# Query features as zero-padded 64-row products, a regrouping of the strips, and new orders on every engine

## The diff under test

The 32-row query product of one strip becomes a 64-row product of two strips, with a weight matrix `Rq2` in which the rows of the other strip are zero. With that, half `w` no longer holds strips 2w and 2w+1, but the strips w and w+2, and the key strips, the exponentials and the scaling follow (`w::2` in place of `2 * w:2 * w + 2`). `Rq` and `own` share space with an output buffer. The orders of the calls on all five engines are new, and some waits stand elsewhere; the sum of the zero products goes from 401 to 366. In the transfer queue the last refill `rows(3)` stands behind `store(G[2])` and ahead of `strips(G[10])`, where it stood behind the latter. The diff, with the long lists of calls cut:

```diff
@@ -67,8 +67,7 @@
         blk = sb("blk", [P, 4, P])
         rrep = sb("rrep", [P, MF])
-        own = sb("own", [P, P])
-        Rq = sb("Rq", [P, P])
+        Rq2 = sb("Rq2", [P, 2, P])
         Rk = sb("Rk", [P, P])
         gains = sb("gains", [P, 5])
@@ -189,6 +188,7 @@
         hqT = [sb(f"hqT_{i}", [P, NB, P], BF16) for i in range(2)]
         X4 = [sb(f"X4_{i}", [P, 2, P]) for i in range(2)]
+        Rq, own = X4[0][:, 0, :], X4[0][:, 1, :]
         FP = pb("FP", 1024)
@@ -238,7 +238,7 @@
                 for x in range(2):
                     for w in range(2):
-                        r = 32 * (2 * w + x)
+                        r = 32 * (2 * x + w)
                         sp.dma_start(cz[g.p][64 * x:64 * x + 32, w, :], cT[r:r + 32, 256 * g.k:256 * g.k + 256])\
                             .then_inc(s(f"cz{g.p}"), 16)
@@ -279,14 +279,14 @@
             sp.dma_start(wffn[:, 2, :], w_down).then_inc(s("f_in"), 16)
             sp.wait_ge(s("kXz"), 2)
-            strips(G[0]); strips(G[1]); load(G[2]); spread(G[0]); strips(G[2]); spread(G[1]); strips(G[3])
-            load(G[3]); strips(G[4]); load(G[4]); strips(G[5]); load(G[5]); strips(G[6]); spread(G[2])
-            rows(2); strips(G[7]); spread(G[3]); load(G[6]); load(G[7]); strips(G[8]); spread(G[4])
-            load(G[8]); store(G[0]); strips(G[9]); store(G[1]); load(G[9]); spread(G[5]); spread(G[6])
-            strips(G[10]); rows(3); store(G[2]); load(G[10]); spread(G[7]); strips(G[11]); store(G[3])
-            load(G[11]); strips(G[12]); store(G[4]); load(G[12]); spread(G[8]); strips(G[13]); store(G[5])
-            spread(G[9]); load(G[13]); strips(G[14]); load(G[14]); spread(G[10]); store(G[6]); strips(G[15])
-            load(G[15]); spread(G[11]); store(G[7]); spread(G[12]); store(G[8]); spread(G[13]); store(G[9])
+            strips(G[0]); strips(G[1]); spread(G[0]); spread(G[1]); strips(G[2]); load(G[2]); strips(G[3])
+            load(G[3]); strips(G[4]); load(G[4]); strips(G[5]); spread(G[2]); load(G[5]); rows(2)
+            strips(G[6]); spread(G[3]); load(G[6]); strips(G[7]); spread(G[4]); load(G[7]); store(G[0])
+            load(G[8]); strips(G[8]); spread(G[5]); store(G[1]); strips(G[9]); spread(G[6]); load(G[9])
+            store(G[2]); rows(3); strips(G[10]); spread(G[7]); store(G[3]); load(G[10]); load(G[11])
+            strips(G[11]); spread(G[8]); store(G[4]); load(G[12]); strips(G[12]); spread(G[9]); store(G[5])
+            load(G[13]); strips(G[13]); spread(G[10]); store(G[6]); strips(G[14]); load(G[14]); spread(G[11])
+            store(G[7]); load(G[15]); strips(G[15]); spread(G[12]); store(G[8]); spread(G[13]); store(G[9])
             spread(G[14]); store(G[10]); spread(G[15]); store(G[11]); store(G[12]); store(G[13])
             store(G[14]); store(G[15])
@@ -374,7 +374,7 @@
                     at(pool, s("fe"), g.k * 4 + 4)
                 for t in range(2):
-                    f = ft[:, t, 2 * w:2 * w + 2, :]
+                    f = ft[:, t, w::2, :]
                     pool.tensor_scalar(f, f, EPS_K, 1.0, ALU.add, ALU.mult).then_inc(s("ftp"), 1)
@@ -387,6 +387,7 @@
                 at(pool, s("att"), g.k * 4 + 4)
+                at(pool, s("X2"), g.k)
                 pool.tensor_tensor(X1[:, :, :], attA[:, :, :].rearrange("p (u h) d -> p u (h d)", u=2),
                                    xall[:, 2 * g.k % 16:2 * g.k % 16 + 2, :], ALU.add).then_inc(s("X1"), 1)
@@ -433,8 +434,10 @@
                 if u == 0:
                     at(pool, s("Gs"), g.k * 2 + 1)
+                    at(pool, s("zr"), g.k * 2 + 1)
                 elif u == 1:
                     at(pool, s("Gs"), g.k * 2 + 2)
+                    at(pool, s("zr"), g.k * 2 + 2)
                 z = Zn[u].rearrange("p (h m) -> p h m", m=64)
                 pool.tensor_tensor(z, z, Gs[u][:, :].unsqueeze(2).to_broadcast([P, H, 64]), ALU.mult).then_inc(s("zn"), 1)
@@ -552,7 +556,6 @@
                 at(act, s("nbA"), g.k // 4 + 1)
-                at(act, s("tA"), g.k)
                 for u in range(2):
                     t = 2 * g.k + u
@@ -586,6 +589,7 @@
             def values1(g):
+                at(act, s("oB"), g.k * 2 - 2)
                 at(act, s("pKV"), g.k + 1)
                 for h in range(2):
@@ -610,8 +614,8 @@
                     at(act, s("f"), g.k * 2 + 2)
                 f = FP[:, :].rearrange("p (i t n) -> p t i n", i=2, t=2)
-                act.activation(ft[:, 0, 2 * w:2 * w + 2, :], f[:, 0], ACT.Exp).then_inc(s("fe"), 1)
-                act.activation(ft[:, 1, 2 * w:2 * w + 2, :], f[:, 1], ACT.Exp, bias=nkst[:, 0:1]).then_inc(s("fe"), 1)
+                act.activation(ft[:, 0, w::2, :], f[:, 0], ACT.Exp).then_inc(s("fe"), 1)
+                act.activation(ft[:, 1, w::2, :], f[:, 1], ACT.Exp, bias=nkst[:, 0:1]).then_inc(s("fe"), 1)
             def shift_rows(g):
@@ -832,6 +837,8 @@
                 v.wait_ge(s("dve_setup"), chain[0])
+            for r in range(4):
+                v.memset(Rq2[32 * r:32 * r + 32, 1 - r % 2, :], 0.0).then_inc(s("Rk"), 1)
             for t in kX:
                 v.memset(t[:, 0:4, :, :], 0.0).then_inc(s("kXz"), 1)
@@ -840,6 +847,8 @@
                                         own[:, :].rearrange("p (h m) -> p h m", m=MF), S1,
                                         rrep[:, :].unsqueeze(1).to_broadcast([P, 4, MF]), ALU.mult, ALU.mult))
+            for r in range(4):
+                v.tensor_copy(Rq2[32 * r:32 * r + 32, r % 2, :], Rq[32 * r:32 * r + 32, :]).then_inc(s("Rk"), 1)
             for r in (0, 64):
                 v.tensor_copy(Rk[r:r + 32, :], Rq[r:r + 32, :]).then_inc(s("Rk"), 1)
@@ -1209,6 +1218,7 @@
                 if u == 0:
                     at(v, s("hx0"), g.k * 5 + 3)
+                    at(v, s("out"), g.k * 2 - 1)
                 elif u == 1:
                     at(v, s("hx1"), g.k * 5 + 3)
@@ -1226,145 +1236,146 @@
             v.wait_ge(s("cst"), 12)
-            weights_sum(); chunk_A(1); gate_reduce(0); weights_rows(); weights_scale(); weights_round(0)
-            gate_reduce(1); gate_mean(); weights_round(1); gate_rows(); weights_round(2); weights_factors()
-            causal(G[0], 0); causal(G[0], 1); causal(G[0], 2); causal(G[0], 3); attend0(G[0]); attend0_den(G[0])
...
+            weights_sum(); chunk_A(1); weights_rows(); weights_scale(); weights_round(0); gate_reduce(0)
+            gate_reduce(1); gate_mean(); causal(G[0], 0); causal(G[0], 1); causal(G[0], 2); causal(G[0], 3)
+            attend0(G[0]); attend0_den(G[0]); attend0_rec(G[0]); attend0_num(G[0]); gate_rows(); stB(G[0]); mvB(G[0])
...
+            second(G[1], 0); quant_clip(G[0]); largest(G[2], 0); less(G[2], 0); quant_rec(G[0]); chunk_A(2)
+            quant_rec(G[4]); less(G[6], 0); chunk_A(3); ffn_out(G[3], 0); token_mix(G[7]); largest(G[6], 1)
...
@@ -1400,7 +1411,7 @@
             pe.wait_ge(s("cmin"), 4)
             mm(MA[:, 0:1], onesm[0:1, :], cmin1[:, :], start=True, stop=True).then_inc(s("cminP"), 1)
-            pe.wait_ge(s("Rk"), 4)
+            pe.wait_ge(s("Rk"), 12)
             pe.wait_ge(s("wk_in"), 48)
             pe.wait_ge(s("wv2"), 2)
@@ -1468,8 +1479,8 @@
             def features(g, w):
                 for x in range(2):
-                    r = 32 * (2 * w + x)
-                    mm(FP[:, 512 * x:512 * x + 256], Rq[r:r + 32, :], qT[r:r + 32, :], start=True, stop=True)
+                    mm(FP[:, 512 * x:512 * x + 256], Rq2[64 * x:64 * x + 64, w, :], qT[64 * x:64 * x + 64, :],
+                       start=True, stop=True)
                 if w == 0:
                     at(pe, s(f"cz{g.p}"), g.half * 128 + 128)
@@ -1495,6 +1506,9 @@
                 if u == 0:
                     at(pe, s("vals"), g.k * 2 + 2)
+                    at(pe, s("WT"), g.k * 4 + 2)
+                elif u == 1:
+                    at(pe, s("WT"), g.k * 4 + 4)
                 for q in range(8):
                     for j in range(2):
@@ -1541,7 +1555,6 @@
                 if u == 0:
                     at(pe, s("QT"), g.k + 1)
-                    at(pe, s("kX"), g.k * 4 + 4)
                 for hh in range(2):
                     for j in range(2):
@@ -1558,9 +1571,7 @@
             def turn1(g, t):
-                if t == 0:
-                    at(pe, s("E"), g.k * 2 + 1)
-                elif t == 2:
+                if t == 2:
                     at(pe, s("E"), g.k * 2 + 2)
                 turn(E1[t // 2], t % 2, "t1")
@@ -1604,8 +1615,6 @@
             def project(g):
-
-                at(pe, s("oT"), g.k + 1)
                 for u in range(2):
                     last = mm(MC[:, 256 + P * u:256 + P * u + P], oT[:, P * u:P * u + P], wpr[:, :], start=True, stop=True)
                 last.then_inc(s("pr"), 1)
-            rows_T(G[0]); values(G[0]); gate_sums(0); weights_rows(); weights_total(); zeros(12, TP, 1)
-            pe.wait_ge(s("kTs"), 1); features(G[0], 0); zeros(18, TP, 1)
...
```

(114 more changed lines are left out.)

1029 lines of the change are left out of this document (460 added, 569 removed).

## The computation

```python
def _layernorm(x, axis=-1, eps=1e-05):
    m, v = jnp.mean(x, axis=axis, keepdims=True), jnp.var(x, axis=axis, keepdims=True)
    return (x - m) / jnp.sqrt(v + eps)

# x, ctx: (64, 64, 128) f32; 16 heads of 8
def L0_xattn(query, key, value, random_features):        # performer, causal, m = 32 features
    q, k, v = split_heads(query), split_heads(key), split_heads(value)
    q, k = q * 128 ** -0.25, k * 128 ** -0.25
    proj_q, proj_k = q @ random_features, k @ random_features      # (8 x 32)
    h_q, h_k = -0.5 * sum(q * q), -0.5 * sum(k * k)
    q_prime = 32 ** -0.5 * (exp(h_q + (proj_q - h_q)) + 1e-4)
    k_prime = 32 ** -0.5 * (exp(h_k + (proj_k - max(h_k))) + 1e-4)
    # for each position t: S += k_t v_t^T, Z += k_t; out_t = (q_t S) / (q_t Z)

def L0_ffn(x):       # x_prev: x moved by one position
    xr, xk = mu_r * x + (1 - mu_r) * x_prev, mu_k * x + (1 - mu_k) * x_prev
    return sigmoid(xr @ W_r.T) * (square(relu(xk @ W_k.T)) @ W_v.T)

def L1_xattn(ctx, x):
    attn = softmax(q(x) k(ctx)^T * 8 ** -0.5)
    gate = 0.5 * mean_of(ctx @ w_la) + 0.5 * max_of(ctx @ w_la)
    attn2 = softmax(gate * attn)
    return ((w * attn2 + (1 - w) * attn) @ v) @ w_proj + b_proj

def L1_ffn(x):       # weights ternary, activations rounded to 8 bits
    return bitlinear(silu(bitlinear(x, w_gate)) * bitlinear(x, w_up), w_down)

x = x + tanh(g_xattn[0]) * L0_xattn(_layernorm(x), ctx, ctx, random_features)
x = x + tanh(g_ffn[0]) * L0_ffn(_layernorm(x))
x = x + tanh(g_xattn[1]) * L1_xattn(ctx, _layernorm(x))
x = x + tanh(g_ffn[1]) * L1_ffn(_layernorm(x))
```

## Baseline

| | us |
|---|---|
| median of 3 runs | 500.12 |
| lowest and highest run | 500.04, 507.09 |
| profiled execution, time / span | 502.34 / 500.4 |
| TensorE busy (share of the span) | 447.7 (89%) |
| TensorE weight loads | 329.6 (66%) |
| VectorE busy | 407.0 (81%) |
| ScalarE busy | 348.2 (70%) |
| GpSimd busy | 341.4 (68%) |
| mean granted clock of TensorE | 0.975 |
| VectorE's statistics of the last refill of x, wait for the transfer | 3.4 |

### One profiled run, no edit

How to read it: one execution, slowest core, us unless ns; L and a number is a source line. 1 busy time by engine, 2 the same in 40 slices (tenths; PEclk the granted TensorE clock), 3 DMA queues, 4 the chain that set the end, 5 groups by cost and what they waited for, 6 DMA issues and landing times.

```text
span 500.4 us, 18610 instructions
## 1 busy us (share of the span) xinstructions
PE 447.7 (89%) x7642; PEld 329.6 (66%) x7670; DVE 407.0 (81%) x1208; ACT 348.2 (70%) x735; POOL 341.4 (68%) x548
## 2 busy tenths in 40 slices
PE   3698989899999999879899999999999999888887
PEld 3157767586758677666667666767777776665776
DVE  6577648677989899865989799889889899899785
ACT  2342547766888787845688778878788877786663
POOL 6115355778786886854876969685979877787821
PEclk9979999999999999975999999999999999999999
DMA  6821101012101120020011110101100000000000
GB/s 187 216 66 30 48 22 36 22 37 59 37 25 29 33 56 8 18 65 24 21 42 35 36 30 26 40 22 29 35 2 19 3 19 8 13 17 1 12 12 24
DMA packets 33013, 18.28 MB, mean 37 GB/s; under 512 B 5281, under 2 KB 32801, under 8 KB 32929
## 3 DMA queue, kind: packets, MB, share of 16 engines
q1 hardware_dynamic: 32352, 17.07, 13.0%
q10 hardware_dynamic: 576, 0.02, 0.1%
HBM read 9.74 MB, written 2.10 MB: 24 GB/s over the span
## 4 chain that ended last, share of the span: by engine, by line
PE 35%; POOL 23%; DVE 20%; ACT 9%; issue 5%; DMA 4%; SPq 3%; POOLq 0%; ACTq 0%; DVEq 0%
PE MC L1579 6%; POOL call L421 5%; PE TP L1556 5%; POOL call L439 3%; POOL ft L378 3%; PE SP L1547 3%; PE FP L1472 2%; PE MA L1501 2%; PE FP L1476 2%; DVE WT L1030 2%; DVE mx L1073 2%; SPq L251 2%; DMA call<-in_ctx 2%; DVE call L1084 2%; POOL kX L384 2%
## 5 line engine op out<-in xcount | busy, mean ns | idle before, releaser
L1556 PE MATMUL TP<-ident,call 128*128 128x128 f32 x512 | 77.5, 283 | 3.8 <-POOL call L439 2.0
L1579 PEld LDWEIGHTS MC<-Vc,ET 128*64 128x64 f32 x2048 | 65.9, 139 | 16.9 <-issue 9.4
L1579 PE MATMUL MC<-Vc,ET 128*64 128x25 f32 x2048 | 72.2, 219 | 3.2 <-DVE X L1225 1.6
L1556 PEld LDWEIGHTS TP<-ident,call 128*128 128x128 f32 x512 | 56.8, 143 | 24.7 <-issue 10.2
L378 POOL TENSOR_SCALAR ft<-ft 128x512 f32<-128x512 f32 x64 | 39.8, 621 | 32.4 <-ACT ft L614 27.9
L439 POOL TENSOR_TENSOR call<-call,Gs 128x1024 f32<-128x1024 f32 x32 | 60.9, 1902 | 1.2
L421 POOL TENSOR_TENSOR call<-call,rsh 128x1024 f32<-128x1024 f32 x32 | 60.9, 1902 | 0.6
L679 ACT ACTIVATE ET<-TP 128x512 f32<-128x512 f32 x64 | 37.0, 594 | 16.9 <-PE TP L1556 16.6
L1073 DVE TENSOR_REDUCE mx<-SP 128x16 f32<-128x1024 f32 x32 | 38.9, 1215 | 11.2 <-PE SP L1547 11.2
L1030 DVE TENSOR_TENSOR WT<-FP,mask 128x512 f32<-128x512 f32 x64 | 42.0, 678 | 3.4 <-PE FP L1489 3.3
L666 ACT ACTIVATE ET<-TP 128x512 f32<-128x512 f32 x64 | 37.1, 595 | 10.3 <-PE TP L1556 10.1
(11 more groups left out here) (219 smaller groups left out, 1100.6 us busy)
## 6 DMA issues: line engine op xcount, KB each, us to landing
Cd<-in_ctx SPq DMA_DIRECT2D x32, 128.0 KB, 2.8
call<-in_ctx SPq DMA_DIRECT2D x4, 512.0 KB, 7.9
xall<-in_x SPq DMA_DIRECT2D x4, 512.0 KB, 4.4
cz<-cT SPq DMA_DIRECT2D x64, 32.0 KB, 1.8
cz<-csq SPq DMA_DIRECT2D x64, 32.0 KB, 1.9
kX<-kT SPq DMA_DIRECT2D x128, 8.0 KB
out_x<-X SPq DMA_DIRECT2D x16, 128.0 KB, 2.0
ffn<-in_L_ffn_w_gate SPq DMA_DIRECT2D x1, 256.0 KB, 4.6
```

Of the source, the lines that this page charges most:

```text
L1556: last = pe.transpose(TP[:, c:c + P], src[:, c:c + P], ident[:, :])
L1579: last = mm(MC[64 * j:64 * j + 64, c + 32 * q:c + 32 * q + 25], weights[:, q, 64 * j:64 * j + 64], Vc[g.p][:, 2 * u + j, q, 0:25], start=T ...
```

## Measured

Faster: a run takes 4.3% less time than it did.

The changed kernel took 480.06 us (median; 479.25 to 481.28), against 500.67 us beside it: a ratio of 0.957, 95% interval 0.950 to 0.964. The forecast was 491.5 us with a range of 483 to 502. Executions of one kernel differ with the clock that TensorE was granted (31 of the old kernel ran from 496.49 us at 0.990 to 506.88 us at 0.963), and the ratios given here leave out the executions that a low clock made more than 1.5% longer than the fastest, so that a ratio can differ from the quotient of two medians.

What follows compares the result with a forecast made beforehand. The prediction took TensorE to bound the steady part. It counted 7 to 8 us won of the 9.3 us at the late refill and 1 us from the start and end orders: 500.1 less 8.5 gives about 491.5 us, range 483 to 502.

Steps and rivals of the forecast that it cites:

- the 64-row query product: Query product padded from 32 to 64 rows: its 22.9 us busy time should stay, within about 1 us.
- The extra memsets and copies: In the start: these, with the extra waits, were to cost some tenths of a microsecond.
- the late refill: Near 210 us: moving `rows(3)` ahead of the strips wins 7 to 8 us of 9.3 in wait and clock.
- the queue's order alone: Transfer queue near 210 us: the new order puts the refill ahead of the strips, about 5 us earlier.
- the new orders around the start and the end may add 1 us: Start and end of the kernel: the new orders there may gain a further 1 us.
- The steady part: Between 100 and 200 us: TensorE bounds it, busy 93.98 of 100 us; the new products hardly take work out.

## Review

### Why the prediction was wrong, and which step failed

The measured outcome is 480.06 us, 20.6 us below the old kernel's 500.67. Its main cause is the new orders of the calls, taken together, with the waits and zero products that were placed with them: with only the query products set back to 32 rows in the changed kernel 481.11 us were measured, 19.9 us below the old kernel's 500.99 beside it, so that the products are worth some 1.05 us there. With the last refill of x put back behind the strips in the changed kernel it took 486.26 us, so that this one place in the transfer order is worth 6.2 us of the 19.9. That leaves 20.6 - 6.2 - 1.05 = 13.4 us to the rest of the orders. This remainder is worked out, on the footing that the parts add, and not measured by an edit of its own; which of the orders make it stays open.

Right: the 64-row query product costs what the 32-row one did. Its busy time was 22.9 us before and 22.5 after, and 22.4 with 32 rows in the changed kernel. The extra memsets and copies, some tenths of a microsecond in the forecast, did not show: with the new products alone in the old kernel the first mask of group 0 came at 44.99 us, and at 44.96 without them.

Right in its mechanism, too large in its size: the forecast said that the late refill opens a hole near 215 to 240 us, that this hole costs a wait and a slow clock, and that 7 to 8 us come back. With this refill alone moved ahead in the old kernel the wait of 3.4 us and the slow stretch from about 223 to 237 us were gone, and 495.37 us were measured against 500.99: 5.6 us. Put back late in the changed kernel, it brought a wait of 5.2 us on VectorE and 5.07 us of idle TensorE. The clock part is real: with the refill left late and 34 zero products put into TensorE's two holes, the three groups after group 5 took 84.9 us in place of 89.7 in the traces, with a wait of 3.6 us still there; the measured times gave a ratio of 0.994 (0.990 to 0.998), about 3 us. Lost clock was worth less here than its count: 14 us less at half the clock, 7 us of TensorE's time, came to 4.8 us in the traces. The forecast had missed that the slow clock came in two stretches, and that the first, at 213 us, began before the refill's wait and stays when the refill is moved. It also gave the early refill to the queue's order alone. With the whole new transfer order in the old kernel the refill was issued at 223.88 us, where the old kernel had 214.18 and the work around it was some 10 us further ahead, and VectorE waited 4.4 us for it: the refill stands behind the store of group 2, which is issued at 205.17 us in the changed kernel and was at 214.81 in the old one. The engines' orders had to bring that store forward.

The step that failed: "the new orders around the start and the end may add 1 us". The term was mis-sized: the other orders made about 13.4 us. The start of VectorE's first row maximum over the scores of each group serves as a milestone, and the milestones of the two traces put the start up to group 5 at 6.5 us less (row maximum of group 5 at 190.3 us in place of 196.8) and the end at 1.5 us less. And around the hole the groups 5 to 8 went from 89.7 to 76.5 us, 13.2 us less, of which the refill explains 8.2 in the old kernel's trace (81.5 with it alone) and 6.5 in the changed kernel's (83.0 with it late); 5 to 6.7 us of that stretch are again the other orders. The slow clock at 213 us is not what makes them: in an old kernel with the refill ahead, that hole filled with zero products, the new products and a later rounding of two weights the stretch ran at the full clock and still took 80.6 us. The forecast looked for one repaired wait, priced it, and gave everything else 1 us, though every engine's order was new.

What the orders do can be seen in the waits. VectorE's row maximum waited 11.2 us for TensorE's scores before, and 1.6 after; GpSimd's scaling of the features waited 27.9 us for ScalarE before, and 4.7 after. Of the 11.2 us, 6.9 lie in groups 5 to 8, and moving the refill alone left 2.0 of these. The 27.9 us stayed when the refill was moved (27.9) and fell with the orders under the old products too (4.2), but GpSimd was busy for 68% of the span and its idle time need not cost anything. The lines of the pages, before and after:

```profile
L1073 DVE TENSOR_REDUCE mx<-SP 128x16 f32<-128x1024 f32 x32 | 38.9, 1215 | 11.2 <-PE SP L1547 11.2
L378 POOL TENSOR_SCALAR ft<-ft 128x512 f32<-128x512 f32 x64 | 39.8, 621 | 32.4 <-ACT ft L614 27.9
```

```profile
L1082 DVE TENSOR_REDUCE mx<-SP 128x16 f32<-128x1024 f32 x32 | 38.8, 1212 | 1.7 <-PE SP L1560 1.6
L378 POOL TENSOR_SCALAR ft<-ft 128x512 f32<-128x512 f32 x64 | 40.0, 625 | 9.5 <-ACT ft L618 4.7
```

The feature products of groups 4 to 8 come 11 to 17 us later in the changed kernel (group 5: 133.0 in place of 116.5 us) while the row maxima of the same groups come earlier: TensorE no longer runs ahead with the first stage of a group while later stages wait. That this is what shortens the start is argued from the two traces, and not shown by a run. The clock is not what shortens it: from 20 to 60 us the changed kernel had a lower mean clock than the old one (0.83 against 0.91), and from 60 to 190 us both had 1.00.

Neither of the two parts that were tried gave the start's gain by itself. With the rounding of two weights moved later on VectorE alone the kernel took 505.41 us (ratio 1.005, 1.001 to 1.009), with the new transfer order alone 504.78 us (1.010, 1.007 to 1.013), against 501.07 us for the old kernel beside them: in both the row maximum of group 0 came near 81 us in place of 74.9. With both the rounding and the new products, beside the refill and 14 zero products, it came at 84.9 us and the kernel took 499.90. With the old start joined to the new rest the kernel took 499.93 us, but the seam had opened a hole of its own (TensorE busy for 2.68 us between 210 and 220 us), so this says nothing on the start. Groups 5 to 8 took 77.6 us behind that seam, near the changed kernel's 76.5. It stays open which of the new orders shorten the start; the two orders that were moved alone, a piece of VectorE's and the queue's, lengthened it.

The steady part was judged rightly: from group 8 to group 15 the old kernel took 168.2 us and the new one 168.5. All the gain lies outside it. The new products did take 0.6 to 0.8 us out of it (168.2 to 167.4 in the old orders, 169.1 to 168.5 in the new ones); the new orders gave as much back.

### What to carry to other kernels

Compare two versions of a pipelined kernel by a milestone in every group: it tells at once which stretch the gain came from, and it would have shown that the steady part had nothing to give while the start and the one hole had 20 us. When all orders change together, don't price the one wait that can be seen and give the rest nothing: leave the range open to the side of the start and the drain. And a piece of one engine's order may be no part that can be taken out: a later rounding on VectorE alone and the new transfer order alone made this kernel slower by 0.5% and 1.0%, 2.5 and 5 us, though both belong to a set of orders that gained.

### What the runs showed of the hardware

A 64-row product on TensorE is cheaper behind another 64-row product than behind a 32-row one: the same key product took 376 ns in the mean behind the 64-row query products, and 428 ns behind 32-row ones in the kernel that differs in nothing else, 3.3 us over 128 instructions. The 428 is a mean of two values: of the four instructions of the key products in a `features` call, the two right behind a 32-row product took 480 ns and the next two 376, and with 64-row query products all four took 376. The starts agree: the first of them started 304 ns after the instruction before it in the one case, and 209 ns in the other (medians). The Trainium skill, "TensorEngine Tiling (Array Packing)", section "Key Properties", says that a change of the tiling mode drains TensorE. The trace agrees with that, 376 against 428 ns. Padding a 32-row product with zeros so that the shape stays the same cost nothing here (428 ns padded, 426 unpadded).

An idle stretch of TensorE cost time twice here. After one from 221 to 222.5 us it was granted half the clock, 0.50, from about 223 to 237 us in the old kernel. With zero products in its two holes there, at 210 and 221 us, the stretch at half the clock was some 3 us, although VectorE's wait was the same, and the three groups took 84.9 us in place of 89.7. The Trainium skill, "TensorE: Matmul & The Clock Gate", Part 1, says that the clock is gated by how busy TensorE has been of late, with two levels, 1.2 and 2.4 GHz. The traces agree: the slow stretches are at 0.50 and the others at 1.00, and in the old kernel both slow stretches between 210 and 240 us follow a hole of TensorE.
